# Router product moved from the expert stage into the output projection of attention

### What is the reference?

```python
x = x + attn_a(_layernorm(x))     # ends in  ctx @ W_proj + b_proj
x = x + ffn(_layernorm(x))
x = x + attn_b(_layernorm(x))     # ends in  out @ Wo.T, no bias
x = x + ffn(_layernorm(x))

def ffn(x, macro_w, micro_w, gate_w, up_w, down_w):
    macro_scores = sigmoid(xf @ macro_w)                 # 4 groups, the best one is taken
    micro_scores = sigmoid(einsum('td,gde->tge', xf, micro_w))   # 2 experts a group, both taken
    ...
    out = einsum('te,tef,efd->td', w, silu(gate) * up, down_w)
```

### What does the change do?

`attention_out` reads the context where it is, adds into x itself (in one operation where there is no bias), writes the statistics directly, and then transposes the residual rows of x, not normalised, and multiplies them by `router_centred`: the router less the mean of its columns, made once at the start. The logits are kept through `finish_stats`. `mixture` multiplies them all by 1/std in one VectorE operation and takes the sigmoid; the normalised rows are written by ScalarE, tile by tile, as x * rstd - mean * rstd, and the stores to DRAM wait for them.

```diff
-def attention_out(nc, name, x, ctx_in, w, identity, stats):
+def attention_out(nc, name, x, ctx_in, w, has_bias, identity, stats, router, logits):
...
+            def turn_ctx(b):
+                wait(pe, cT_ready, b - 1)
                 for t in range(TPB):
-                    last = pe.transpose(p_cT[:, u, t * P:(t + 1) * P], cx[:, u, t, :], identity[:])
...
+                    last = pe.transpose(p_cT[:, b % 2, t * P:(t + 1) * P], ctx_in[:, TPB * b + t, :], identity[:])
+                last.then_inc(c_turned, 1)
+
+            def multiply(b):
+                pe.wait_ge(cT_ready, b + 1)
+                wait(pe, y_read, b - 1)
...
+            def turn_x(b):
+                pe.wait_ge(x_ready, b + 1)
+                wait(pe, xT_ready, b - 1)
+                for t in range(TPB):
+                    last = pe.transpose(p_xT[:, b % 2, t * P:(t + 1) * P], x[:, TPB * b + t, :], identity[:])
+                last.then_inc(x_turned, 1)
+
+            def route(b):
+                pe.wait_ge(xT_ready, b + 1)
+                wait(pe, log_copied, b - 1)
+                for t in range(TPB):
+                    last = pe.matmul(p_log[:, b % 2, NS * t:NS * (t + 1)], xT[:, b % 2, t * P:(t + 1) * P], router[:],
+                                     start=True, stop=True)
+                last.then_inc(log_ready, 1)
+
+            for n in range(NB + 3):
+                if n < NB:
+                    turn_ctx(n)
+                if 0 <= n - 2 < NB:
+                    turn_x(n - 2)
+                if 0 <= n - 1 < NB:
+                    multiply(n - 1)
+                if 0 <= n - 3 < NB:
+                    route(n - 3)
...
+            def add(b):
+                tiles = slice(TPB * b, TPB * (b + 1))
+                dve.wait_ge(y_ready, b + 1)
+                if has_bias:
...
+                    dve.tensor_tensor(x[:, tiles], x[:, tiles], y[:, b % 2], ALU.add).then_inc(x_ready, 1)
+                else:
+                    dve.tensor_tensor(x[:, tiles], x[:, tiles], p_y[:, b % 2], ALU.add).then_inc(x_ready, 1)
+
+            def copy_logits(b):
+                dve.wait_ge(log_ready, b + 1)
+                dve.tensor_copy(logits[:, TPB * b:TPB * (b + 1)].rearrange("p t n -> p (t n)"),
+                                p_log[:, b % 2, 0:TPB * NS]).then_inc(log_copied, 1)
+
+            def count(b):
+                dve.wait_ge(x_ready, b + 1)
+                for t in range(TPB * b, TPB * (b + 1)):
+                    dve.bn_stats(stats[:, t, :], x[:, t, :])
+
+            for n in range(NB + 2):
+                if n < NB:
+                    add(n)
+                if n >= 2:
+                    copy_logits(n - 2)
+                if n < NB:
+                    count(n)
...
 (mixture, TensorE: the loop of transposes and router products is gone)
-            for n in range(NB + 1):
-                if n < NB:
-                    front(n // 2, n % 2)
-                if n > 0:
-                    back((n - 1) // 2, (n - 1) % 2)
...
 (mixture, ScalarE)
-            in_turns(act, step, NB // 2, 2)
-            for u in range(2):
-                act.wait_ge(log_copied[u], NB // 2)
+            act.wait_ge(logits_ready, 1)
             act.activation(sig[:], logits[:], ACT.Sigmoid).then_inc(sig_ready, 1)
+            act.wait_ge(less_mean_ready, 1)
+            for t in range(NT):
+                act.activation(rows_all[:, t, 0:D], x[:, t, :], ACT.Identity, scale=rstd[:, t:t + 1],
+                               bias=less_mean[:, t:t + 1]).then_inc(xn_ready, 1)
...
 (mixture, VectorE)
-            two_ahead(dve, front, back, NB // 2)
+            dve.tensor_tensor(logits[:], logits[:], rstd[:].rearrange("p (t o) -> p t o", o=1)
+                              .to_broadcast([P, NT, NS]), ALU.mult).then_inc(logits_ready, 1)
+            dve.scalar_tensor_tensor(less_mean[:], mean[:], -1.0, rstd[:], ALU.mult, ALU.mult).then_inc(less_mean_ready, 1)
...
 (mixture, stores to DRAM)
+                sp.wait_ge(xn_ready, (q + 1) * QT)
                 sp.dma_start(by_tile[:, tiles], rows_all[:, tiles]).then_inc(rows_stored, 16)
...
 (the constants, once)
+                pe.matmul(p_mean[:], shares[:], ffn["router"][:], start=True, stop=True).then_inc(mean_ready, 1)
...
+                dve.tensor_tensor(ffn["router_centred"][:], ffn["router"][:], p_mean[:], ALU.subtract)
```

More of the change, by code:

```diff
@@ L1117, in _ @@
             pipeline(sp, step, first=-3)
-def attention_out(nc, name, x, ctx_in, w, identity, stats):
+def attention_out(nc, name, x, ctx_in, w, has_bias, identity, stats, router, logits):
+    NS = RG + EXPERTS
     with Phase(nc, name) as ph:
-        cx = ph.sb("cx", [P, 2, TPB, D], F32)
         cT = ph.sb("cT", [P, 2, SEQ], F32)
+        xT = ph.sb("xT", [P, 2, SEQ], F32)
         y = ph.sb("y", [P, 2, TPB, D], F32)
-        st = ph.sb("st", [P, 2, TPB, 6], F32)
         p_cT = ph.ps("p_cT", [P, 2, SEQ])
         p_y = ph.ps("p_y", [P, 2, TPB, D])
[L1129 to L1132, removed]
+        p_xT = ph.ps("p_xT", [P, 2, SEQ])
+        p_log = ph.ps("p_log", [P, 2, SEQ])
+        c_turned, cT_ready, y_ready, y_biased, x_ready, x_turned, xT_ready, log_ready, log_copied = (
+            ph.sem(n) for n in ("c_turned", "cT_ready", "y_ready", "y_biased", "x_ready", "x_turned", "xT_ready",
+                                "log_ready", "log_copied"))
+        y_read = y_biased if has_bias else x_ready
         block = ph.block()
@@ L1136, in _ @@
         def _(pe):
-            def front(i, u):
-                pe.wait_ge(copied[u], i + 1)
-                wait(pe, cT_ready[u], i)
+            def turn_ctx(b):
+                wait(pe, cT_ready, b - 1)
                 for t in range(TPB):
-                    last = pe.transpose(p_cT[:, u, t * P:(t + 1) * P], cx[:, u, t, :], identity[:])
[L1142 to L1146, removed]
-                for t in range(TPB):
-                    last = pe.matmul(p_y[:, u, t, :], cT[:, u, t * P:(t + 1) * P], w["o"][:], start=True, stop=True)
-                last.then_inc(y_ready[u], 1)
@@ L1151, in _ @@
-            one_ahead(pe, front, back, NB // 2)
+                    last = pe.transpose(p_cT[:, b % 2, t * P:(t + 1) * P], ctx_in[:, TPB * b + t, :], identity[:])
[3 more added lines that the diff above has]
+                wait(pe, y_read, b - 1)
+                for t in range(TPB):
+                    last = pe.matmul(p_y[:, b % 2, t, :], cT[:, b % 2, t * P:(t + 1) * P], w["o"][:],
+                                     start=True, stop=True)
+                last.then_inc(y_ready, 1)
@@ L1153, in _ @@
+            for n in range(NB + 3):
[7 more added lines that the diff above has]
+                    route(n - 3)
         @block.scalar
         def _(act):
[L1155 to L1164, removed]
+            for n in range(NB + 2):
+                if n < NB:
+                    act.wait_ge(c_turned, n + 1)
+                    wait(act, y_ready, n - 1)
+                    act.copy(cT[:, n % 2, :], p_cT[:, n % 2, :]).then_inc(cT_ready, 1)
+                if 0 <= n - 2 < NB:
+                    b = n - 2
+                    act.wait_ge(x_turned, b + 1)
+                    wait(act, log_ready, b - 1)
+                    act.copy(xT[:, b % 2, :], p_xT[:, b % 2, :]).then_inc(xT_ready, 1)
@@ L1166, in _ @@
         @block.vector
         def _(dve):
[L1168 to L1188, removed]
@@ L1190, in _ @@
-            two_ahead(dve, front, back, NB // 2)
-def mixture(nc, name, x, mean, rstd, w, identity, token_rows, expert_rows, stats, out_rows):
+            def add(b):
+                tiles = slice(TPB * b, TPB * (b + 1))
+                dve.wait_ge(y_ready, b + 1)
+                if has_bias:
+                    dve.tensor_tensor(y[:, b % 2], p_y[:, b % 2],
+                                      w["bo"][:].rearrange("p (o d) -> p o d", o=1).to_broadcast([P, TPB, D]),
+                                      ALU.add).then_inc(y_biased, 1)
+                    dve.wait_ge(y_biased, b + 1)
+                    dve.tensor_tensor(x[:, tiles], x[:, tiles], y[:, b % 2], ALU.add).then_inc(x_ready, 1)
+                else:
+                    dve.tensor_tensor(x[:, tiles], x[:, tiles], p_y[:, b % 2], ALU.add).then_inc(x_ready, 1)
@@ L1196, in mixture @@
+def mixture(nc, name, x, mean, rstd, w, identity, logits, token_rows, expert_rows, stats, out_rows):
     NS = RG + EXPERTS
@@ L1199, in mixture @@
         rows_all = ph.sb("rows_all", [P, NT, ROW], F32)
-        xT = ph.sb("xT", [P, 2, SEQ], F32)
-        logits = ph.sb("logits", [P, NT, NS], F32)
+        less_mean = ph.sb("less_mean", [P, NT], F32)
         sig = ph.sb("sig", [P, NT, NS], F32)
@@ L1240, in mixture @@
         p_y = ph.ps("p_y", [P, SEQ])
-        p_log, p_rank, y_bank = p_gu[:, 0], p_gu[:, 1], (p_y, p_token)
-        xn_ready, turned, xT_ready, log_ready, log_copied = (
-            ph.sems(n, 2) for n in ("xn_ready", "turned", "xT_ready", "log_ready", "log_copied"))
```

(20 more changed lines are left out.)

### What did one profiled run look like?

The page is one execution under the profiler, slowest core; times in us unless marked ns, Lnnn a source line. Parts: engine busy times, 40 slices in busy tenths (PEclk is TensorE's granted clock), DMA queues, the critical chain, the costliest instruction groups (busy, mean ns, idle before and its releaser), DMA issues. The chain is left out here.

```text
span 2485.7 us, 54107 instructions
## 1 busy us (share of the span) xinstructions
PE 1900.6 (76%) x16204; PEld 1141.3 (46%) x16204; DVE 1615.7 (65%) x3248; ACT 1231.4 (50%) x2501; POOL 502.2 (20%) x943
## 2 busy tenths in 40 slices
PE   2748888888888876499936768998899898558994
PEld 1402111112111125489934535555555555548994
DVE  5868888888888857734456555555555554774443
ACT  1527777777777763123314345555555554312331
POOL 0410000000000000256623400000000000015662
PEclk9959999999999997589977879999999999758997
DMA  6821111111111100456646911111111110045666
GB/s 171 292 82 43 41 41 43 40 41 42 40 42 42 40 9 0 69 207 226 227 139 196 293 58 54 52 54 55 54 53 54 55 54 18 0 69 188 231 232 208
DMA packets 178194, 239.55 MB, mean 96 GB/s; under 512 B 23934, under 2 KB 134270, under 8 KB 178093
## 3 DMA queue, kind: packets, MB, share of 16 engines
q1 hardware_dynamic: 169389, 220.28, 28.7%
q0 software_dynamic: 8704, 17.98, 2.8%
HBM read 89.38 MB, written 75.91 MB: 66 GB/s over the span
## 5 line engine op out<-in xcount | busy, mean ns | idle before, releaser
L925 DVE TENSOR_REDUCE Aa_neg_max<-Aa_p_max 128x2 f32<-128x1024 f32 x512 | 608.1, 1221 | 93.5 <-PE Aa_p_max L1020 93.3
L993 ACT ACTIVATE Aa_probs<-Aa_p_sc 128x512 f32<-128x512 f32 x1024 | 559.0, 603 | 162.8 <-PE Aa_p_sc L1031 162.8
L566 DVE TENSOR_REDUCE Ba_neg_max<-Ba_p_max 128x1 f32<-128x128 f32 (+3 forms) x512 | 220.8, 483 | 182.5 <-PE Ba_p_max L686 179.9
L649 ACT ACTIVATE Ba_probs<-Ba_p_sc 128x256 f32<-128x256 f32 (+3 forms) x512 | 215.1, 440 | 196.1 <-PE Ba_p_sc L713 195.9
L1043 PE MATMUL Aa_p_ctx<-Aa_probs,Aa_vs 128*9 128x512 f32 x2048 | 270.3, 600 | 11.2 <-ACT Aa_ctx_sb L984 11.0
L1031 PE MATMUL Aa_p_sc<-Aa_qs,Aa_ks 51*128 51x512 bf16 x1024 | 200.3, 388 | 102.3 <-ACT Aa_probs L993 102.3
L1020 PE MATMUL Aa_p_max<-Aa_ks,Aa_qs 48*128 48x512 bf16 x1024 | 202.7, 394 | 55.9 <-DVE Aa_neg_max L925 33.9
L1020 PEld LDWEIGHTS Aa_p_max<-Aa_ks,Aa_qs 48*128 48x128 bf16 x1024 | 49.8, 94 | 321.0 <-issue 170.3
L711 PE MATMUL Ba_p_sc<-Ba_qs,Ba_ks 111*128 111x256 bf16 (+3 forms) x512 | 150.4, 307 | 22.2 <-DMA Ba_qs<-Ba_max_rows 21.7
L685 PE MATMUL Ba_p_max<-Ba_ks,Ba_qs 108*128 108x128 bf16 (+3 forms) x512 | 137.0, 305 | 25.5 <-DMA Ba_ks<-k_rows 23.2
L1031 PEld LDWEIGHTS Aa_p_sc<-Aa_qs,Aa_ks 51*128 51x128 bf16 x1024 | 49.8, 94 | 228.0 <-ACT Aa_probs L993 216.4
(11 more groups left out here) (360 smaller groups left out, 3554.1 us busy)
## 6 DMA issues: line engine op xcount, KB each, us to landing
Fe_slot_gate_up<-all_gate_up SPq DMA_DIRECT2D x68, 512.0 KB
Ge_slot_gate_up<-all_gate_up SPq DMA_DIRECT2D x68, 512.0 KB
Aa_ks<-k_rows SPq DMA_DIRECT2D x128, 96.0 KB
v_strips<-Bp_strips SPq DMA_DIRECT2D x16, 616.0 KB, 5.7
k_rows<-Bp_parts SPq DMA_DIRECT2D x16, 436.5 KB, 3.9
Ba_ks<-k_rows SPq DMA_DIRECT2D x32, 218.2 KB
q_rows<-Ap_parts SPq DMA_DIRECT2D x16, 384.0 KB, 2.6
k_rows<-Ap_parts SPq DMA_DIRECT2D x16, 384.0 KB, 2.6
```

The source lines that it names most:

```text
L566: last = dve.tensor_reduce(neg_max[:, v, col + r:col + r + 1], p_max[:, m % 2, r, 0:P * (2 * half + r + 1)], AX.X, ALU.max, negate=True)
L649: act.activation(probs[:, prob(v, s), first:SEQ], p_sc[:, bank(v, s), first:SEQ], ACT.Exp)\
L925: dve.tensor_reduce(neg_max[:, v, :, m // TPB, m % TPB], p_max[:, slot(c, m + (m >= TURN))], AX.X, ALU.max, negate=True).then_inc(max_done, 1)
L993: act.activation(probs[:, e % NP, :], p_sc[:, bank(c, e), :], ACT.Exp).then_inc(exps, 1)
```

### How long did it take before?

| | before |
|---|---|
| median of 3 runs | 2479.17 us |
| profiled execution, time / span | 2487.55 / 2485.7 us |
| mean granted clock of TensorE | 0.909 |
| TensorE busy (matmul) | 1900.6 us, 76% |
| VectorE busy | 1615.7 us, 65% |
| ScalarE busy | 1231.4 us, 50% |
| GpSimd busy | 502.2 us, 20% |
| copy of context, Ao (L1170), 16 | 6.7 us, 426 ns each |
| addition of bias, Ao (L1176), 16 | 10.9 us, 684 ns each |
| addition of x, Ao (L1180), 16 | 11.1 us, 692 ns each |
| statistics, Ao (L1184), 64 | 14.0 us |
| first part of an expert slot's result (L1369), 128x128 on ScalarE | 368 ns each |

### Did it help?

Run time went down by 3.6%.

The changed kernel took 2393.64 us (median of 4 runs, 2391.28 to 2398.31) beside 2479.4 us for the kernel before (4 runs, 2476.3 to 2480.84): a ratio of 0.9643, 95% interval 0.9619 to 0.9666. The profiled execution has a span of 2396.5 us, 89.2 us less than that of before.

The account below looks back on a forecast made before the run. The prediction saw VectorE pacing the projection, then everything waiting on half-clock TensorE router work. It summed 2479.2 - 80.4 (removed stretches less scaling) + 3.2 (added costs) = 2402 us, range 2390 to 2422.

Parts of the forecast that it names:

- The removed stretch: Router transposes and products behind each projection: 41.2 us removed, 0.9 us of VectorE logit scaling added, twice, saving 80.4 us.
- The merged stage: Projection stage with router work: passes to TensorE at 2.7 us a sequence, against 3.08 before, keeping about 50 us.
- the deeper pipeline and a slow start: In each projection stage: a pipeline three sequences deep and a slow start cost perhaps 2 us each time.
- the 3.2 us in the sum: Whole kernel: the amount added back after taking 80.4 us off 2479.2 us, giving 2402 us.
- Fitting under VectorE's load: Projection stage: twelve added TensorE instructions, 1.2 us a sequence, make 2.7 us, near VectorE's 3.08, so length stays.
- The clock: Merged stage staying at half clock: about 5.3 us a sequence, some 38 us more per stage, 2480 us; given little chance.
- ScalarE's row writes: Expert stage: 64 writes of some 0.37 us end about 27 us after the logits, fetch table some 43 us after; off path.
- The constants: Constant stage at the start: gains one small product, under 1 us.

### Why was the prediction right, and where a term was off?

The main cause of the 86 us (2479.4 to 2393.6 us): before, the router's transposes and products had a stretch of their own, 41 us in each of the two expert stages, in which TensorE was busy all the time at half clock and everything behind the router waited for it. The change puts this work in among the wide products of the projection stage, where TensorE had idle time and keeps full clock. The stretch from the projection to the sigmoid fell from 47.1 to 5.5 and 5.7 us, and the two projection stages together did not grow: they went from 111.8 to 105.7 us. With VectorE's work in them left as heavy as before they took 114.3 us, and the kernel still kept about 80 of the 89 us that the ratio of 0.9643 stands for. With the lighter VectorE work, but the router's loop put behind the projection's loop instead of among it, the kernel took 29 us more, nearly all of it at half clock.

- **The removed stretch.** The prediction took 41.2 us off and put 0.9 us for scaling the logits in its place, twice: 80.4 us. Measured were 41.7 and 41.4 us, 83.1 in all. The scaling took 0.96 us. The 2.7 us more are for the most part ScalarE's table load of 1.28 us, which had stood behind the last logits and now runs beside the scaling but for 0.3 us. The Trainium skill (ScalarE: Activation LUTs, What ACT_TABLE_LOAD costs) gives about 1283 ns for a load; the trace agrees.
- **The merged stage: this term was off.** The prediction said that the stage would change hands to TensorE at 2.7 us a sequence, keep its length of about 50 us, and lose some 2 us each time to the deeper pipeline and a slow start. These do not go together: a period of 2.7 instead of 3.08 us would have made each stage 6 us shorter, and the sum had nothing for that. Nor do its terms add up to the 3.2 us in the sum, since twice 2 us and up to 1 us for the constants are 4 to 5. For stage A the size was right (55.9 to 58.1 us), but its period is 3.06 us and not 2.7: TensorE waits in every period until the two additions have made x ready. For stage B it was wrong by 10 us (55.9 to 47.6 us, where 2 more were forecast). Without a bias x is ready 0.72 us sooner, TensorE never waits, and the period is 2.61 us. The prediction named the addition that B loses and gave it no price. With the zero bias added in B too, the kernel took 10 us more and the period of B was 3.06 us again; at a like clock the addition makes the stage 8.5 us longer. This term is most of the difference between the 2402 us that were forecast and the 2393.6 measured.
- **Fitting under VectorE's load.** The prediction put TensorE's 2.7 us beside VectorE's 3.08 and took nothing for the router's work in the stage. This held: with VectorE's old work (both copies and the bias in B) put back into the merged stage, about 80 of the 89 us were kept. The lean vector work without the router in the stage brought 41 us by itself. Together they do not bring the sum, since in the merged stage TensorE, and its wait for x, set the pace.
- **The clock.** The danger named was a merged stage at half clock, and 2480 us. It did not come: from about 11 us into stage A, and from about 6 us into stage B, the granted clock was 1.00. The prediction also said that the clock had stayed at half from the projection stage of before through the router's; it had come back to 1.00 between (950 to 970 us) and fell again at the stage's end. That the clock was the real risk is shown by the router's loop run behind the projection's loop, in the same stage: TensorE fell from full to half clock within 5 to 10 us, in stage B without a wait in the 8.7 us before, and the kernel took 29 us more. The Trainium skill (TensorE: Matmul & The Clock Gate, Part 1: The HAM clock gate) says that the throttled state is the default and that activity releases it; two states are what these traces show. It is not enough, though, that TensorE is busy in the profile's sense: it was busy for all of 980 to 1000 us before the change, at 0.50.
- **ScalarE's row writes.** Forecast were 0.37 us each, an end 27 us after the logits, a first fetch at 43 us, and no cost. They came every 0.38 us and the last ended 25.8 us after the logits; the fetch came at 44.0. By the Trainium skill (ScalarE: Activation LUTs, What ACT_TABLE_LOAD costs) an ACTIVATE takes 186 ns and 0.833 ns an element, each pointer operand adds about 93 ns, and consecutive ones overlap by about 93 ns. That gives an estimate of 186 + 107 + 2 x 93 = 479 ns for these writes, 386 ns from start to start; the trace has 479 ns each and 385 ns from start to start, in agreement. With every row written twice the fetch came 15.2 us later in each expert stage and the kernel took 33 us more, so 9.4 us of room are left. Written by VectorE the same rows cost 30 us: the choice of engine is part of the gain.
- **The constants.** Under 1 us was forecast, and 0.9 us measured.

Not tried: a separate router loop held at full clock by other work, which would show directly whether interleaving brings anything besides the clock. An estimate says that it brings about nothing: with the sixteen sequences at their full-clock 1.28 us, the stages with the separate loop would have lasted 57.3 and 47.9 us, beside 58.1 and 47.6 us with the work mixed.

### What carries over to other kernels?

When TensorE alone sets the time of a stretch, look first at the clock it was granted: narrow products and transposes by themselves ran at half clock throughout in the kernel before, or fell to it within 5 to 10 us, and the same instructions in among wide products took half the time. Before adding up two savings, ask which engine sets the pace once the first is made: 41 us of lean vector work shrank to 7 to 9 when TensorE had become the limit. And where one engine's result is the other's input within a pipeline step, price the chain between them and not only each engine's sum: one addition of 0.69 us was worth 8 to 10 us in 16 sequences.

### What was not expected of the hardware?

The granted clock fell from 1.00 to 0.50 while TensorE's profile showed no idle time at all: in the separate router loop of stage B, 8.7 us after TensorE's last wait, 4 transposes and 8 passes with 12 columns went from 1.28 to 2.46 us a sequence and stayed there for the 21 us that were left. In stage A the same fall came about 5 us into the loop, there with a wait of 1.11 us beside it, and lasted for 33 us. The projection's own loop just before had run at 1.00 with TensorE busy for 7.1 of 10 us. In the merged stage, where each sequence has 8 passes with 128 columns more, the clock rose and held, even with 0.2 to 0.5 us of waiting in every period.
